# First attention: maxima in pairs on two row halves of TensorE, near key tiles and bias products moved

**Trace summary.** One profiled execution on the slowest core, in us unless ns is written; L12 is line 12 of the kernel. 1 busy time (PEld: TensorE's weight loads), 2 busy tenths in 40 slices (PEclk: granted clock), 3 DMA queues, 4 the chain that ended last, 5 costly groups with the idle time before them and its releaser, 6 DMA issues. The chain is left out here.

```text
span 5090.4 us, 115530 instructions
## 1 busy us (share of the span) xinstructions
PE 4873.3 (96%) x33636; PEld 2498.8 (49%) x33636; DVE 4096.8 (80%) x8742; ACT 3113.8 (61%) x4636; POOL 1024.1 (20%) x828
## 2 busy tenths in 40 slices
PE   7799999999999999999999999999899989899899
PEld 4333333333333333333333333333688867688776
DVE  7588888888888888888888888897688844688755
ACT  5366666666666666666666666666666722566621
POOL 3311111111111111111111111110433310233210
PEclk8699999999999999999999999999899999999999
DMA  6422212122222221221212211122300000000000
GB/s 197 87 51 59 57 51 56 50 57 59 52 55 55 53 56 51 59 56 51 56 50 57 59 51 51 50 54 62 109 1 0 13 6 0 19 0 0 21 25 21
DMA packets 255914, 243.96 MB, mean 48 GB/s; under 512 B 86413, under 2 KB 199249, under 8 KB 253905
## 3 DMA queue, kind: packets, MB, share of 16 engines
q1 hardware_dynamic: 244592, 214.83, 16.1%
q0 software_dynamic: 8976, 26.77, 2.6%
q10 hardware_dynamic: 2256, 1.21, 0.1%
HBM read 210.72 MB, written 31.72 MB: 48 GB/s over the span
## 5 line engine op out<-in xcount | busy, mean ns | idle before, releaser
L840 DVE TENSOR_REDUCE group_max<-shared_ps 128x1 f32<-128x512 f32 x4048 | 2672.0, 686 | 388.7 <-PE shared_ps L588 316.6
L755 ACT ACTIVATE probs<-scores 128x1024 f32<-128x1024 f32 x2048 | 1986.8, 1022 | 985.5 <-DVE scores L815 707.1
L588 PE MATMUL shared_ps<-keys,max_queries 96*128 96x512 bf16 x4052 | 1406.8, 382 | 1.9 <-DVE group_max L840 1.0
L615 PE MATMUL scores<-queries,keys 98*128 98x512 bf16 (+3 forms) x4096 | 1224.5, 370 | 4.6 <-ACT probs L755 2.9
L630 PE MATMUL out_ps<-probs,values 128*17 128x512 f32 x8192 | 1078.9, 598 | 5.3 <-ACT probs L755 0.6
L588 PEld LDWEIGHTS shared_ps<-keys,max_queries 96*128 96x128 bf16 x4052 | 389.0, 96 | 1095.6 <-DVE group_max L840 599.4
L309 POOL TENSOR_TENSOR near_window<-near_bias,one_f 128x1536 bf16<-128x1536 f32 x128 | 351.6, 2747 | 2736.3 <-DVE max_parts L834 2127.8
L615 PEld LDWEIGHTS scores<-queries,keys 98*128 98x128 bf16 x4096 | 366.1, 98 | 304.6 <-ACT probs L755 60.6
L1608 ACT ACTIVATE sim_prob<-sim_prob,shift,norm 128x256 f32<-128x256 f32 x512 | 300.6, 591 | 23.7 <-DVE shift L1810 22.8
L641 PEld LDWEIGHTS shared_ps<-block_q,block_table 96*128 96x128 bf16 x4096 | 235.5, 114 | 106.5 <-issue 66.1
L641 PE MATMUL shared_ps<-block_q,block_table 96*128 96x32 bf16 x4096 | 274.6, 233 | 0.2
(11 more groups left out here) (206 smaller groups left out, 5700.8 us busy)
## 6 DMA issues: line engine op xcount, KB each, us to landing
keys<-k_parts SPq DMA_DIRECT2D x384, 96.0 KB, 2.1
values<-v_wide SPq DMA_DIRECT2D x448, 68.0 KB, 1.9
keys<-k_parts SPq DMA_DIRECT2D x384, 64.0 KB, 2.0
keys<-k_parts SPq DMA_DIRECT2D x128, 132.0 KB, 2.4
head_q<-q_parts POOLq DMA_DIRECT2D x96, 128.0 KB, 5.3
keys<-k_parts SPq DMA_DIRECT2D x384, 32.0 KB, 1.8
queries<-q_parts SPq DMA_DIRECT2D x768, 16.0 KB, 1.7
max_queries<-q_parts SPq DMA_DIRECT2D x762, 16.0 KB, 1.6
```

The lines of the kernel that those rows point to most:

```text
L588: mm = pe.matmul(bank, max_queries[par][:, t * P:(t + 1) * P], keys[par][0:ROWS, (t + TPC * g) * P:(t + TPC * (g + 1)) * P], start=True, s ...
L615: mm = pe.matmul(out[:, 0:cut], keys[par][:, tile * P:(tile + 1) * P], queries[par][:, 0:cut], start=True, stop=True)
L755: act.activation(probs[s % 4][:], scores[s % 2][:], ACT.Exp).then_inc(exp_done, 1)
L840: dve.tensor_reduce(group_max[par][:, k:k + 1], bank, AX.X, ALU.max).then_inc(max_read, 1)
```

**Starting point.**

| | before |
|---|---|
| time, median of 3 runs | 5090.53 us (5085.51 to 5097.70) |
| the profiled execution's span | 5090.4 us |
| PE (TensorE matmul) busy | 4873.3 us, 96% |
| PEld (weight load) busy | 2498.8 us, 49% |
| DVE (VectorE) busy | 4096.8 us, 80% |
| ACT (ScalarE) busy | 3113.8 us, 61% |
| POOL (GpSimd) busy | 1024.1 us, 20% |

**Task.**

```python
qkv = q @ in_proj_weight.T + in_proj_bias          # 1 x 4096 x 768, heads of 16
scores = einsum('bhid,bhjd->bhij', qh / 4, kh)
rel = clip(pos[None, :] - pos[:, None], -64, 64) + 64
bias_r = einsum('bhid,rd->bhir', qh, rel_pe)
bias = take_along_axis(bias_r, rel, axis=-1)       # by distance, clipped at 64
attn = softmax(scores + bias, axis=-1)
out = einsum('bhij,bhjd->bhid', attn, vh)
```

**Modification.** The stacked products are reordered, and the keys get 16 more rows (`EXTRA` to `ALL_ROWS`). A maximum is now a product over 64 rows (0 to 63) or over 50 rows (64 to 113), in turn, with other parts of the queries for the maxima; two following maxima are issued back to back, one on each half of the rows, into two banks. A turn is now: values, a pair of maxima, four scores, a pair of maxima. The bias products come at the end of the second and third turn instead of the first and second. The near additions of VectorE go to score pairs 0, 2, 4, 6 and 10 instead of 2, 3, 4, 5 and 10, and the order of the key tiles follows; the reciprocal and the final product of the previous chunk come at slots 6 and 7 instead of 1 and 2. There are more loads for the added rows. The scores use rows 0 to 97 as before.

```diff
...
-Q_PARTS = (0, 0, 0, 1, 1, 2)
-K_RUNS = (3, 2, 1)
+Q_PARTS = (0, 0, 0, 1, 2, 1)
+K_RUNS = (3, 1, 2)
+
+EXTRA = ROWS + MROWS
+ALL_ROWS = EXTRA + D
+MAX_HALVES = (slice(0, 64), slice(64, ALL_ROWS))
+MAX_Q_ROWS = ((0, 0), (D, 0), (2 * D, 0), (3 * D, 1), (4 * D, 0), (5 * D, 0), (EXTRA, 1))
+MAX_QUERY_DMAS = 16 * len(MAX_Q_ROWS)
+KEY_DMAS = 16 * (len(K_RUNS) + 1)
...
     TOTAL = HEADS * CHUNKS
-    SLOT_SCORES = ((0, 1), (2, 3), (), ())
-    ORDER = (5, 6, 7, 8, 0, 9, 1, 10, 2, 11, 3, 4, 12, 13, 14, 15, 16, 17, 18, 19, 20, 31,
+    ORDER = (0, 5, 6, 7, 1, 8, 9, 10, 2, 11, 12, 13, 3, 4, 14, 15, 16, 17, 18, 19, 20, 31,
-    NEAR_SPANS = {2: [(0, 0, 192, 1, 64)], 3: [(0, 64, 320, 2, 0)], 4: [(0, 192, 448, 3, 0)],
-                  5: [(0, 320, 512, 4, 0), (1, 448, 512, 5, 0)], 10: [(1, 0, 64, 0, 192)]}
+    NEAR_SPANS = {0: [(0, 0, 192, 1, 64)], 2: [(0, 64, 320, 2, 0)], 4: [(0, 192, 448, 3, 0)],
+                  6: [(0, 320, 512, 4, 0), (1, 448, 512, 5, 0)], 10: [(1, 0, 64, 0, 192)]}
     NEAR_PAIRS = tuple(NEAR_SPANS)
-    NEAR_SLOTS = {30: 2, 31: 3, 2: 4, 3: 5, 14: 10}
+    NEAR_SLOTS = {25: (0,), 29: (2,), 1: (4,), 5: (6,), 13: (10,)}
     MAX_GROUPS = TPC * (TILES // TPC)
-    CLEARED = 12
+    CLEARED = 14
...
         queries = [sb(f"queries{i}", [ROWS + MROWS, CH], BF16) for i in range(2)]
-        max_queries = [sb(f"max_queries{i}", [ROWS, CH], BF16) for i in range(2)]
+        max_queries = [sb(f"max_queries{i}", [ALL_ROWS, CH], BF16) for i in range(2)]
...
         max_uses = [("max", i) for i in range(MAX_GROUPS)]
-        SHARED_USES = (max_uses[:4] + [("bias", 0)] + max_uses[4:8] + [("bias", 1)]
-                       + max_uses[8:ROWS_SLOT] + [("rows", 0)] + max_uses[ROWS_SLOT:] + [("sum", 0)])
+        SHARED_USES = (max_uses[:8] + [("bias", 0)] + max_uses[8:12] + [("bias", 1)]
+                       + max_uses[12:ROWS_SLOT] + [("rows", 0)] + max_uses[ROWS_SLOT:] + [("sum", 0)])
...
         ident_ready = sem("ident_ready")
-        PIECES = ((0, 8, 5), (8, 16, 7), (16, 24, 12), (24, WIN_TILES, 15))
+        PIECES = ((0, 8, 6), (8, 16, 7), (16, 24, 12), (24, WIN_TILES, 15))
...
             h, c = place(n)
-            for t, which in enumerate(Q_PARTS):
-                eng.dma_start(max_queries[par][t * D:(t + 1) * D, :],
+            for row, which in MAX_Q_ROWS:
+                eng.dma_start(max_queries[par][row:row + D, :],
...
                     row += rows
+                sp.dma_start(keys[par][EXTRA:ALL_ROWS, a * P:b * P],
+                             k_parts[bass.ds(h, 1), 0:D, bass.ds(c * CH + a * P, (b - a) * P)]
+                             ).then_inc(keys_in[par][j], 16)
...
             pool.memset(one_b[:], 1.0).then_inc(cleared, 1)
+            for i in range(2):
+                pool.wait_ge(cleared, CLEARED - 2 + i)
+                pool.memset(max_queries[i][ROWS:EXTRA, :], 0.0).then_inc(cleared, 1)
...
-            def max_group(n, par, k, bank, first=False):
+            def max_waits(n, par, k, first=False):
                     pe.wait_ge(window_ready, n + 1)
+                    pe.wait_ge(cleared, CLEARED)
                 if k == 0 or first and k == TPC:
-                    pe.wait_ge(max_queries_in[par], (n // 2) * QUERY_DMAS + QUERY_DMAS)
+                    pe.wait_ge(max_queries_in[par], (n // 2) * MAX_QUERY_DMAS + MAX_QUERY_DMAS)
                 if first and k == TPC:
-                    pe.wait_ge(keys_in[par][0], 48)
+                    pe.wait_ge(cleared, CLEARED)
+                    pe.wait_ge(keys_in[par][0], KEY_DMAS)
                         if a <= last_tile < b or (g == 0 and j == 0):
-                            pe.wait_ge(keys_in[par][j], (n // 2) * 48 + 48)
-                near = {0: [(0, t + 1, P), (1, t + 2, 0)],
+                            pe.wait_ge(keys_in[par][j], (n // 2) * KEY_DMAS + KEY_DMAS)
+
+            def near_of(k):
+                t, g = k % TPC, k // TPC
+                return {0: [(0, t + 1, P), (1, t + 2, 0)],
                         TILES // TPC - 1: [(TPC - 1, t, 2 * P)]}.get(g, [])
-                mm = pe.matmul(bank, max_queries[par][:, t * P:(t + 1) * P],
-                               keys[par][0:ROWS, (t + TPC * g) * P:(t + TPC * (g + 1)) * P],
-                               start=True, stop=not near)
-                for i, (pos, slab, u) in enumerate(near):
+
+            def max_tile(par, k, bank, near_stands=False):
+
+                t, g = k % TPC, k // TPC
+                rows = MAX_HALVES[k % 2]
+                return pe.matmul(bank, max_queries[par][rows, t * P:(t + 1) * P],
+                                 keys[par][rows, (t + TPC * g) * P:(t + TPC * (g + 1)) * P],
+                                 start=not near_stands, stop=True, skip_group_check=True)
+
+            def max_near(par, k, bank, opens=False):
+                mm = None
+                for i, (pos, slab, u) in enumerate(near_of(k)):
                     mm = pe.matmul(bank[:, pos * P:(pos + 1) * P], near_window[par][:, slab, u:u + P],
-                                   ident_b[:], start=False, stop=i == len(near) - 1)
+                                   ident_b[:], start=opens and i == 0, stop=True, skip_group_check=True)
+                return mm
+
+            def max_group(n, par, k, bank, first=False):
+
+                max_waits(n, par, k, first)
+                mm = max_tile(par, k, bank)
+                mm = max_near(par, k, bank) or mm
+
+            def max_pair(n, par, k, banks, near_first):
+
+                max_waits(n, par, k)
+                near = bool(near_of(k))
+                if near and near_first:
+                    for i in range(2):
+                        max_near(par, k + i, banks[i], opens=True)
+                for i in range(2):
+                    mm = max_tile(par, k + i, banks[i], near_stands=near and near_first)
+                    if not near or near_first:
+                        mm.then_inc(max_ready, 1)
+                if near and not near_first:
+                    for i in range(2):
+                        max_near(par, k + i, banks[i]).then_inc(max_ready, 1)
...
                 out = scores[s % 2][:, c % 2, :]
-                mm = pe.matmul(out[:, 0:cut], keys[par][:, tile * P:(tile + 1) * P],
+                mm = pe.matmul(out[:, 0:cut], keys[par][0:EXTRA, tile * P:(tile + 1) * P],
                 if cut < CH:
-                    mm = pe.matmul(out[:, cut:CH], keys[par][:, (tile + TILES) * P:(tile + TILES + 1) * P],
+                    mm = pe.matmul(out[:, cut:CH], keys[par][0:EXTRA, (tile + TILES) * P:(tile + TILES + 1) * P],
...
-            def max_slot(n, par, bias, slot, ahead):
-
+            def max_slots(n, par, bias, slot, ahead):
                     return
-                bank_free(n, bias, "max", slot)
-                bank = shared("max", slot)
+                for i in range(2):
+                    bank_free(n, bias, "max", slot + i)
+                banks = (shared("max", slot), shared("max", slot + 1))
+                near_first = slot % 4 == 2
                 if k < MAX_GROUPS:
-                    max_group(n + 1, 1 - par, k, bank)
+                    max_pair(n + 1, 1 - par, k, banks, near_first)
                 else:
-                    max_group(n + 2, par, k - MAX_GROUPS, bank)
+                    max_pair(n + 2, par, k - MAX_GROUPS, banks, near_first)
                     pv_quad(n, par, turn)
-                    for i in range(4):
-                        slot = 4 * turn + i
-                        if slot == ROWS_SLOT and ahead:
-                            if ahead == 2:
-                                bank_free(n, bias, "rows", 0)
-                            max_to_rows(n + 1, 1 - par)
-                        max_slot(n, par, bias, slot, ahead)
-                        for c in SLOT_SCORES[i]:
-                            if turn < QUADS - 2:
-                                score(n, par, 4 * (turn + 2) + c)
-                            elif ahead:
-                                score(n + 1, 1 - par, 4 * (turn - QUADS + 2) + c)
-                    if bias and turn < 2:
-                        bank_free(n, bias, "bias", turn)
-                        make_bias(n + NEXT_GEN, (par + NEXT_GEN) % 2, turn)
+                    if 4 * turn == ROWS_SLOT and ahead:
+                        if ahead == 2:
+                            bank_free(n, bias, "rows", 0)
+                        max_to_rows(n + 1, 1 - par)
+                    max_slots(n, par, bias, 4 * turn, ahead)
+                    for c in range(4):
+                        if turn < QUADS - 2:
+                            score(n, par, 4 * (turn + 2) + c)
+                        elif ahead:
+                            score(n + 1, 1 - par, 4 * (turn - QUADS + 2) + c)
+                    max_slots(n, par, bias, 4 * turn + 2, ahead)
+                    if bias and turn in (1, 2):
+                        bank_free(n, bias, "bias", turn - 1)
```

(23 more changed lines are left out.)

**Forecast.** TensorE was taken to set the pace at 26.3 us a chunk; afterwards VectorE's 23.0 + 2.5 = 25.5 us, 0.8 us less, times 128 chunks some 105 us. Forecast 4985 us, 4850 to 5105 us in 8 of 10 cases.

**Effect.** Run time went up by 2.4%.

The changed kernel takes 5214.62 us (median of 4 runs, 5210.48 to 5216.0), the kernel before 5091.82 us beside it: a ratio of 1.0242, 95% interval 1.0228 to 1.0257. The change makes it 123 us slower; 4985 us was forecast, with 5105 us as the upper end.

What follows compares the result with a forecast made beforehand.

Steps and rivals of the forecast that it cites:

- The row halves share the array: First attention, maxima on TensorE: row halves run side by side as column strips do, a pair about 0.27 us, not 0.44 us.
- TensorE saves 0.13 us in a plain turn: Plain turn: pairs save 0.34 us, two more switches cost about 0.2 us, leaving some 0.13 us, 1.0 us a chunk.
- TensorE sets the pace before, VectorE is hidden: First attention before the change: TensorE busy 998.5 us of a millisecond at 26.3 us a chunk, VectorE needing 23.0 us.
- The moved bias product falls where the near addition and the division stand: VectorE in a chunk: one bias product is covered there; the other, transposes and small gaps leave about 2.5 us idle.
- The strongest way to slower: Both engines in lockstep: bias products 2.0, transposes 1, gaps 1 us atop 23.0, 27.0 us a chunk, about 5180 us; slower 0.22.
- VectorE's small slack: VectorE during a 1.0 us bias product: holds little work, as a pair wants two of three banks; hidden only in part.
- The added loads have room: Loads for the added rows: they go to queues with room, at a DMA share of 0.23.

**Why the prediction was wrong.**

The forecast was faster, 4985 us; the change is slower, 5214.62 against 5091.82 us.

**The main cause** is the moves that came with the pairs, not the pairs. With only the row halves, and all else in its old place, the kernel takes 5051 us, 0.76% less than before; with only the moved near additions, division and bias products it takes 5185 us, 1.9% more; with both, 5215 us. The moves make VectorE late. It stands idle for 4.5 us a chunk, where it stood idle for 3.3 us before and for 3.1 us with the pairs alone, and TensorE then waits for banks that VectorE has yet to read: 65.4 of its 77.8 us of idle time in the millisecond shown after the change, against 23.0 us with the pairs alone, where the view has these two waits for banks:

```profile
PE shared_ps L611 <- DVE group_max L888: 14.5, 77, 0.3
PE shared_ps L689 <- DVE group_max L888: 8.5, 38, 0.2
```

That VectorE's full work is part of the cause shows when its reductions are halved: the changed kernel then takes 5001 us and the kernel before 5037 us, and the loss is gone.

Behind it is a chain that had been covered: a near addition on VectorE waits for scores, the exponential waits for the addition, and the scores after next need the buffer that the exponential reads. Before, the additions stood at the end of the last turn and in the first, and behind them TensorE had the transposes (0.66 us) or a bias product (1.0 us) to do while the chain ran. It helped the other way too: VectorE had the additions to do while the bias product ran. Two places show it:

- The last turn grew from 3.48 to 4.40 us, because the additions of pairs 0 and 2 now run in the turns just before and in it. With the additions and the division put back, and the bias products left late, it took 3.44 us. The timeline of the changed kernel in that turn (idle time and its releaser in brackets):

```profile
1510.77 0.37 DVE L865 TENSOR_TENSOR scores<-scores,near_bias 128x192 f32<-128x192 f32 x1 [0.30 <-PE scores L663]
...
1512.38 0.39 PE L611 MATMUL shared_ps<-keys,max_queries 64*128 64x512 bf16 x2 [0.36 <-DVE group_max L890]
...
1513.32 0.11 PEld L663 LDWEIGHTS scores<-queries,keys 98*128 98x128 bf16 x2 [0.40 <-ACT probs L803]
...
1514.63 0.65 PE L698 MATMUL shared_ps<-ident_f,out_copy 128*128 128x128 f32 x4 [0.38 <-DVE group_max L890]
```

  VectorE waits for scores and falls behind with the maxima, TensorE waits for a bank (0.36 us), then the weights of the scores wait for the exponential, then the transposes for a bank again (0.38 us). The four scores take 1.16 us to the next work here (1512.70 to 1513.86), 0.97 us in a plain turn, so the wait for the exponential costs about 0.2 us: of the 0.92 us by which the turn grew the banks are the larger part. With everything put back but the pairs, the same place shows no idle time of TensorE ahead of scores or transposes, and the addition comes behind the scores without a wait:

```profile
1505.83 0.49 PE L663 MATMUL scores<-queries,keys 98*128 98x512 bf16 x2
...
1506.91 0.36 DVE L863 TENSOR_TENSOR scores<-scores,near_bias 128x192 f32<-128x192 f32 x1
...
1507.05 0.66 PE L698 MATMUL shared_ps<-ident_f,out_copy 128*128 128x128 f32 x4
```

- The first three turns grew from 10.56 to 11.10 us, where the pairs alone take 10.63 us. With the pairs and only the bias products late they took 11.40 us in chunks at clock 1.00 (12.05 us over all chunks, 5246 us for the kernel): no bias product stands in the first turn any more, and the scores of the second wait for exponentials. In the changed kernel itself the granted clock stayed at 1.00 in the millisecond shown, so the clock has no part in its loss.

At clock 1.00 the loss divides so, in this order: from the pairs alone, 25.96 us a chunk, late bias products bring 0.83 us (26.79 us), and the new places of the near additions and the division on top another 0.53 us (27.32 us). The whole times, 5246 us and 5215 us, suggest that the new places give something back; that is only the clock, which fell in the one kernel and not in the other. The other order, new places with early bias products, was not measured, nor the additions without the division.

Step by step:

- *The row halves share the array, and a pair costs about 0.27 us instead of 0.44 us.* Right in kind: a pair and its switch take 0.32 us, where two maxima and theirs took 0.52 us. The Trainium skill, TensorEngine Tiling (Array Packing), Key Properties, says that different tiles can load weights and multiply in parallel; the 0.32 us agrees.
- *TensorE saves 0.13 us in a plain turn.* Too small: 0.23 us (2.82 to 2.59 us). It is TensorE's own time: with the reductions halved the plain turn still takes 2.60 us.
- *TensorE sets the pace before, VectorE is hidden.* Not quite: halving VectorE's reductions takes 51 us from the kernel before too. So there was less to win on TensorE alone than its 998.5 busy us of 1000 suggested.
- *The moved bias product falls where the near addition and the division stand, so VectorE's idle time is some 2.5 us a chunk.* This is the step that failed. VectorE's busy time was right, 834.56 us x 27.32 / 1000 = 22.8 us a chunk (23.0 us forecast), but it is idle for 4.5 us. The maxima behind the first and the second bias product find VectorE idle like this, in the kernel with the pairs alone:

```profile
1513.59 2.58 DVE L888 TENSOR_REDUCE group_max<-shared_ps 128x1 f32<-128x512 f32 x4 [0.48 <-PE shared_ps L611]
1517.35 2.58 DVE L888 TENSOR_REDUCE group_max<-shared_ps 128x1 f32<-128x512 f32 x4 [1.18 <-PE shared_ps L611]
```

  and like this in the changed kernel:

```profile
1524.27 2.58 DVE L890 TENSOR_REDUCE group_max<-shared_ps 128x1 f32<-128x512 f32 x4 [1.14 <-PE shared_ps L611]
1528.20 0.69 DVE L890 TENSOR_REDUCE group_max<-shared_ps 128x1 f32<-128x512 f32 x1 [1.34 <-PE shared_ps L618]
```

  So it was the old places, with additions beside the first bias product, that kept VectorE busy; in the new ones both bias products leave it idle for over 1 us. I laid VectorE's work beside TensorE's as if either could be shifted; the additions are links between scores and exponentials, and putting them elsewhere leaves the turn before without anything to cover them. With the same moves on single maxima the chunk already grows by 0.83 us.
- *The strongest way to slower: the two engines in lockstep, the bias products, the transposes and 1 us of gaps added to VectorE's work, 27.0 us a chunk, 5180 us.* This rival, given 0.22 with all that is slower, came nearest: 27.3 us and 5214.62 us, and VectorE's idle time does stand at the bias products (1.14 and 1.34 us above) and behind the transposes (0.70 us). But its cause is the moves, which it did not name. The reason that the forecast gave for VectorE's small slack, a pair's want of two of the three banks, is not it: the pairs alone take 25.96 us, and with each maximum waiting for its own bank the chunk still takes 27.0 us at clock 1.00 (5210 us in all).
- *The added loads have room.* DMA share 0.25 after 0.23; no wait of note goes back to them.

**What to carry to other kernels.**

Before work is moved off a full engine's schedule, ask what it was covering: here a bias product of 1.0 us and the transposes hid a chain through three engines, and moving the first and taking the additions away from both cost more than the faster matmuls won. A change that bundles a faster operation with new places is worth taking apart, since the faster part alone was 0.76% ahead. When one engine gets faster, test the next one by halving its work: 51 us before and 213 us after told how far VectorE had come onto the path. And before two runs are compared, compare their granted clocks chunk by chunk: a fall of the clock hid the gain of 0.3 us a chunk that came of letting each maximum wait for its own bank, and it made the new places of the additions, a cost of 0.53 us a chunk, look like a gain.

**What the runs showed of the hardware.**

Row halves of 64 and 50 rows, each with 512 columns, ran side by side with 0.32 us from a pair to the next work. Waits slowed TensorE a second time, through its clock. With the pairs and late bias products it stood still, in three waits, for 0.83 us between 1507.0 and 1510.5 us of the trace; the granted clock then fell to 0.50, and a product with the values took 1.84 us to the next work instead of 0.98 us. The idle share of the whole did not tell where this happens: the changed kernel was idle for 7.8% of the millisecond and its clock stayed at 1.00, while with each maximum waiting for its own bank TensorE was idle for 4.4% and the clock fell to 0.50 in two of 11 chunks.
